# The last attention tile of a decoder layer: softmax denominators from products with ones, and turned probabilities copied by VectorE

## The chip, the core and the metric

The kernel runs on one core of a Trainium2 chip. The metric is the device time of one execution in microseconds (us); lower is better. The engines are TensorE (PE in the profile), VectorE (DVE), ScalarE (ACT), GpSimd (POOL) and SyncE (SP). Each works off its own queue of instructions in order, and they wait for one another by semaphores.

## What is computed

The reference is one decoder layer over 8 tiles of 128 tokens with 256 features: causal attention with 16 heads of 16, a cross attention over a context, and a mixture of 16 experts with a shared one. The change touches the attention of the last tile alone:

```
scores = jnp.einsum('bhqd,bhkd->bhqk', q, k) / jnp.sqrt(jnp.float32(DH))
mask = jnp.tril(jnp.ones((Sq, Sq), bool))
scores = jnp.where(mask[None, None], scores, -jnp.inf)
attn = jax.nn.softmax(scores, axis=-1)
out = jnp.einsum('bhqk,bhkd->bhqd', attn, V)
out = out.transpose(0, 2, 1, 3).reshape(Bsz, Sq, D)
out = out @ W_o.T
...
x = x + _L0_attn_ref(_layernorm(x, axis=-1), ...)
x = x + _L0_xattn_ref(_layernorm(x, axis=-1), ctx_2048, ctx_2048, ...)
x = x + _L0_ffn_ref(_layernorm(x, axis=-1), ...)
```

The cross attention sums its scores over all tiles before it goes on (`masked.sum(axis=0)`), so nothing behind the attention can be finished before the last tile has left it.

## The kernel before

All data is f32. The work on each engine is written out by hand in one block per engine, in the order in which the engine does it; waits on semaphores hold the engines together. The attention is a loop over tiles i = 0 to 7 (`B` = 8), with stages of neighbouring tiles woven into one another: while tile i goes through its softmax, tile i-1 is normalized and projected, and tiles i+1 and i+2 are prepared. In the last round, i = 7, nothing is prepared any more.

A tile's 16 heads are worked in `NC` = 4 pieces of `CH` = 4 heads; piece n = 4i + r. For the last tile these are pieces 28 to 31. A piece goes through these steps:

- `row_max(n)` (VectorE, L1206): the negated maximum of each score row.
- `exps(n)` (ScalarE, L980): four exponentials of 128x128, each with an accumulator that gives the row sums (the denominators, tile `den`). Each is followed by an instruction that reads the accumulator out. It may start only when piece n-2 has been turned, since `pr_s` has two buffers.
- `prob_transpose(n)` (TensorE, L547): turns the four heads into PSUM bank 2, of which there is one, so it waits until the copy of piece n-1 has emptied it.
- `prT_out(n)` (ScalarE, L970): copies the 128x512 of bank 2 into `prT`.
- `weigh_values(n)` (TensorE, L559): multiplies by the values, into the lower half of bank 6.

When a tile's four pieces are through, its denominators are brought to the layout of its output: `denominators` (VectorE, L1275, reciprocal of 128x16), `spread_rden` (GpSimd, L404, each repeated 16 times), `rden_transpose` (TensorE, L570, into the upper half of bank 6), `rdT_out` (ScalarE, L970, copy to `rdT`, which lies in `bxT`), and `out_normalize` (VectorE, L1287) multiplies the output by them. Then come `out_project` (TensorE, L582), `residual_attention` (VectorE, L1291), the layer norm `x1_variance` (L1189 to L1191), GpSimd's power (L393) and `x1_normalize` (L1194), and `cross_transpose` (TensorE, L594) with `x1T_out` (ScalarE, L970), which turn the tile for `cross_scores` (L603). `gates` (TensorE, L638) and `gates_out` (VectorE, L1279) are work for the cross attention that fills TensorE in the last round.

TensorE's order in the last round, i = 7, before the change: turn 27, `gates` of pair 1, turn 28, weigh 26 and 27, `gates` of pair 2, turn 29, `out_project(6)`, turn 30, weigh 28 and 29, turn 31, weigh 30 and 31, `rden_transpose(7)`, `cross_transpose(6)`, `cross_scores` of tiles 0 and 1, `out_project(7)`.

Of the kernel before, what the change touches and what calls it, by code (L numbers as in the profile page):

```python
# [17 lines left out]
T = 128  # L18
B = 8
# [11 lines left out]
CH = 4  # L31
# [71 lines left out]
def decoder_layer(nc, x, x_t, ctx_in, table, table_b, table_r, w_m, w_q, w_kv, w_out, ln_q, ln_kv, wh, wh_t, wg, wo, gn,  # L103
# [5 lines left out]
    with ctx:  # L109
        def sb(name, shape, dt=f32):  # L110
            return ctx.enter_context(nc.sbuf_tensor(name, shape, dt))
# [36 lines left out]

        kbd = sb("kbd", [128, 2, 2, 2, T])
        mean_w = sb("mean_w", [128, 128])  # L150
        xh = sb("xh", [128, 2, D])
        xT = sb("xT", [128, 2, KD, T])
        lat = sb("lat", [128, 2, QP + KP])
# [46 lines left out]
        pe_w_mean, dve_centred, dve_latents = sem("pe_w_mean"), sem("dve_centred"), sem("dve_latents")  # L200
        dve_block_hot, act_block_numbers, pool_block_numbers = sem("dve_block_hot"), sem("act_block_numbers"), sem("pool_block_numbers")

        set_ones, set_pool, set_mean = sem("set_ones"), sem("set_pool"), sem("set_mean")

        (pe_latents, pe_latents_T, pe_keys_values, pe_queries, pe_qk_T, pe_scores, pe_probs_T,
         pe_weighed, pe_rden_T, pe_attn_out, pe_x1_T, pe_cross_scores) = [sem(n) for n in (
# [2 lines left out]
        pe_gates, dve_gates, act_last_gates = sem("pe_gates"), sem("dve_gates"), sem("act_last_gates")  # L209
        pe_wh_square, pe_ctx_keys, pe_ctx_values = sem("pe_wh_square"), sem("pe_ctx_keys"), sem("pe_ctx_values")  # L210

        chain = sem("chain")
        (dve_x_var, dve_queries, dve_qk_T, dve_row_max, dve_x1, dve_x1_var,
         dve_x1_normed, dve_latents_var, dve_latents_normed, dve_attn_normed, dve_rden) = [sem(n) for n in (
# [171 lines left out]
        def _(pool):  # L386
            nc.gpsimd.memset(halfpow[:], -0.5).then_inc(set_pool, 1)
            nc.gpsimd.memset(v_s[:], 0.0).then_inc(set_pool, 1)
            pool.wait_ge(set_pool, 2)

            def rsqrt(kind, b, ready, done):
                pool.wait_ge(ready, b + 1)
# [17 lines left out]
            for i in range(B):  # L410
# [3 lines left out]
                    rsqrt_latent(i + 2)  # L414
                if tiles(i - 1):
                    rsqrt(LX1, i - 1, dve_x1_var, pool_x1_rstd)
            spread_rden(B - 1)
            rsqrt(LX1, B - 1, dve_x1_var, pool_x1_rstd)

            def rsqrt_pair(kind, q, ready, done):  # L420
# [48 lines left out]
        def _(pe):  # L469
# [61 lines left out]
            def scores(b):  # L531
# [7 lines left out]
                                  skip_group_check=True)  # L539
                last.then_inc(pe_scores, 1)  # L540

            def prob_transpose(n):
                pe.wait_ge(act_exp, n + 1)
                if n >= 1:
                    pe.wait_ge(act_probs_T, n)
                for h in range(CH):
                    last = tr(bank[2][:, h * T:(h + 1) * T], pr_s[:, n % 2, h, :], idf)  # L547
                last.then_inc(pe_probs_T, 1)

            def weigh_values(n):  # L550
                b, c = n // NC, n % NC
                pe.wait_ge(act_probs_T, n + 1)
                if c == 0:
                    pe.wait_ge(dve_attn_normed, b) if b else pe.wait_ge(act_ctx_keys, 3)
                half, par = c // 2, c % 2
                for h in range(CH):
                    v0 = (4 * half + h) * 2 * DH
                    v0 = VB - DH + v0 if par else v0
                    last = mm(bank[6][2 * DH * h:2 * DH * (h + 1), half * T:(half + 1) * T],  # L559
                              v_s[:, b % 3].rearrange("p a n -> p (a n)")[:, v0:v0 + 2 * DH], prT[:, n % PR, h, :],  # L560
                              start=c == 0, stop=c == NC - 1, skip_group_check=True)
                last.then_inc(pe_weighed, 1)

            def out_bank(b):
                return bank[3] if b < B - 1 else bank[0]
# [104 lines left out]
            for i in range(B):  # L670
# [43 lines left out]
                prob_transpose(n + 2)  # L714
                weigh_values(n)
                weigh_values(n + 1)
                if tiles(i + 1):
                    mask(i + 1, 2)
                if tiles(i - 2) and i < B - 1:
# [3 lines left out]
                    queries(i + 2)  # L723
            prob_transpose(NC * B - 1)
            weigh_values(NC * B - 2)
            weigh_values(NC * B - 1)
            rden_transpose(B - 1)
            cross_transpose(B - 2)
            cross_scores(0)
            cross_scores(1)  # L730
            out_project(B - 1)
# [237 lines left out]
        def _(act):  # L969
            copy = lambda o, i: nc.scalar.activation(o, i, ACT.Copy)  # L970

            def exps(n):
                act.wait_ge(dve_row_max, n + 1)
                if n >= 2:
                    act.wait_ge(pe_probs_T, n - 1)
                if n >= 2 * NC and n % NC == 0:
                    act.wait_ge(dve_rden, n // NC - 1)
                for h in range(CH):
                    d0 = n % NC // 2 * 8 + 2 * h + n % 2
                    last = nc.scalar.activation(pr_s[:, n % 2, h, :], score_bank(n)[:, h * T:(h + 1) * T], ACT.Exp,  # L980
                                                bias=mx[:, n % 4, h:h + 1], accum_out=den[:, n // NC % 2, d0:d0 + 1])
                last.then_inc(act_exp, 1)

            def kv_out(b):
# [70 lines left out]
            for i in range(B):  # L1055
                n = NC * i
                if tiles(i + 1):
                    kv_out(i + 1)
                if i == B - 1:
                    x1T_out(i - 2)  # L1060
                if tiles(i - 1):
                    prT_out(n - 1)
                if i == 0:
                    ctx_keys_out(1, 0)
                if i == 1:
                    ctx_values_out(1, 1)
                exps(n)
                if i == 0:
                    ctx_keys_out(1, 1)
                if tiles(i - 1):  # L1070
                    rdT_out(i - 1)
                exps(n + 1)
                prT_out(n)
                exps(n + 2)
                if i == 0:
                    ctx_values_out(1, 0)
                prT_out(n + 1)
                exps(n + 3)
                prT_out(n + 2)
                if tiles(i - 2) and i < B - 1:  # L1080
                    x1T_out(i - 2)
            prT_out(NC * B - 1)
            rdT_out(B - 1)
            x1T_out(B - 2)
            x1T_out(B - 1)


# [91 lines left out]
        def _(dve):  # L1179
# [102 lines left out]
            def out_normalize(b):  # L1282
# [3 lines left out]
                    dve.wait_ge(pe_attn_out, b - 1)  # L1286
                V.tensor_tensor(oT[:, b % 2, :, :].rearrange("p k t -> p (k t)"), bank[6][:, 0:D], rdT, ALU.mult).then_inc(dve_attn_normed, 1)  # L1287

            def residual_attention(b):
                dve.wait_ge(pe_attn_out, b + 1)  # L1290
                V.tensor_tensor(x1_s[:, b, :], bank[3 if b < B - 1 else 0][:, 0:D], x_s[:, b, :], ALU.add).then_inc(dve_x1, 1)  # L1291
# [26 lines left out]
            for i in range(B):  # L1318
                if tiles(i - 1):
                    denominators(i - 1)  # L1320
                if tiles(i + 1):
                    q_out(i + 1)
                for r in range(NC):
                    row_max(NC * i + r)
                if i == 0:
                    dve.wait_ge(ld_ln, 32)
                if tiles(i + 2):
                    latent_variance(i + 2)
                if i >= B - 2:
                    gates_out(i - (B - 2))  # L1330
                if tiles(i - 1):
                    out_normalize(i - 1)
                if i == B - 1:
                    gates_out(2)
                if tiles(i + 1):
                    qk_out(i + 1)
                if tiles(i + 2):
                    latent_normalize(i + 2)
                if tiles(i - 1):
                    residual_attention(i - 1)  # L1340
                if tiles(i + 2):
                    latents_out(i + 2)
                if tiles(i - 1):
                    x1_variance(i - 1)
                    x1_normalize(i - 1)
                if tiles(i + 3):
                    x_variance(i + 3)
            denominators(B - 1)
            out_normalize(B - 1)
            residual_attention(B - 1)  # L1350
            x1_variance(B - 1)
            x1_normalize(B - 1)
# [263 lines left out]
```

## Time and profile before

| | us |
|---|---|
| runs | 270.98, 271.16, 275.06 |
| median | 271.16 |
| the profiled execution's own time | 272.12 |
| its span, first to last instruction | 270.3 |
| granted TensorE clock, mean | 0.999 |

The profile is of one execution of 272.12 us; its span is 270.3 us, and 1.8 us lie around it. All times in the trace are counted from the span's start. A matmul of f32 data shows as more than one instruction in the trace, so that four transposes stand as x4 but four products with the values as x8; matmul ends are modelled. "idle before" is the time that an engine stood still ahead of an instruction, with the work that ended the wait.

### The profile page before, as it was taken

How to read it: one execution, taken by the hardware profiler on the slowest of the kernel's cores; microseconds unless marked ns; L12 is line 12 of the kernel's file. 1: busy time of each engine (PE TensorE's matmuls, PEld its weight loads, DVE VectorE, ACT ScalarE, POOL GpSimd, SP SyncE). 2: the span in 40 equal slices, each digit the busy share in tenths (PEclk: the TensorE clock that was granted, in tenths of full speed). 3: DMA queues.
4: the chain of work that ended last, by engine and by line, in shares of the span. 5: the costliest groups of instructions: out<-in, count | busy, mean ns of one | idle time of the engine just before them, and what ended most of it. 6: DMA issues, size and time to landing. Idle time of an engine off the chain costs nothing.

```text
span 270.3 us, 4960 instructions
## 1 busy us (share of the span) xinstructions
PE 243.6 (90%) x1518; PEld 171.4 (63%) x1518; DVE 152.1 (56%) x460; ACT 126.7 (47%) x461; POOL 91.2 (34%) x106
## 2 busy tenths in 40 slices
PE   2979886989899999998877999979999999999995
PEld 1555454556556566677656878746777777777783
DVE  1456735887888876653489748855222222222275
ACT  1143857584949586792033431602443433434330
POOL 2110101111111120101166200475677767777351
PEclk9999999999999999999999999999999999999999
DMA  7999977500000080000000300032233333344394
GB/s 212 261 316 369 366 164 165 128 2 2 1 1 2 6 299 1 4 0 2 0 0 0 132 26 0 5 78 84 82 109 97 103 93 99 113 93 108 102 362 159
DMA packets 20706, 28.02 MB, mean 104 GB/s; under 512 B 2688, under 2 KB 17674, under 8 KB 20682
## 3 DMA queue, kind: packets, MB, share of 16 engines
q1 hardware_dynamic: 16395, 18.71, 23.2%
q0 software_dynamic: 2976, 8.13, 10.3%
q10 hardware_dynamic: 1311, 0.88, 1.2%
q8 instruction: 13, 0.21, 0.3%
q14 instruction: 11, 0.09, 0.1%
HBM read 21.55 MB, written 6.16 MB: 103 GB/s over the span
## 4 chain that ended last, share of the span: by engine, by line
PE 68%; DVE 11%; DMA 6%; ACT 6%; issue 5%; POOL 1%; SPq 1%; ACTq 0%; POOLq 0%; DVEq 0%
PE bank L872 13%; PE bank L882 8%; PE bank L805 6%; PE bank L547 5%; PE bank L506 5%; ACT pr_s L980 4%; PE bank L537 3%; PE bank L559 3%; PE bank L582 3%; PE bank L855 2%; DMA x_s<-expert_out 2%; PE bank L863 2%; DVE kbd L1216 2%; PE bank L522 2%; PE bank L479 2%
## 5 line engine op out<-in xcount | busy, mean ns | idle before, releaser
L980 ACT ACTIVATE pr_s<-bank,mx 128x128 f32<-128x128 f32 x128 | 46.7, 419 | 0.0
L872 PE MATMUL bank<-gu_s,bxT 128*128 x124 | 42.1, 462 | 1.9 <-DVE bxT L1519 1.9
L1525 DVE TENSOR_TENSOR pr_s<-bank,pr_s 128x176 f32<-128x176 f32 x31 | 10.6, 341 | 49.9 <-ACT pr_s L1144 49.2
L970 ACT ACTIVATE prT<-bank 128x512 f32<-128x512 f32 (+1 forms) x63 | 32.4, 514 | 11.8 <-PE bank L547 11.2
L464 POOL DMA_INDIRECT expert_out<-by,prT x31 | 31.0, 1000 | 17.2 <-ACT by L970 10.8
L459 POOL DMA_INDIRECT qx_s<-ffn_in,prT x31 | 30.1, 973 | 13.9 <-issue 7.9
L980 ACT ACTIVATION_READ_ACCUMULATOR pr_s<-bank,mx 128x1 f32 x128 | 33.3, 260 | 0.0
L882 PE MATMUL bank<-dn_s,prT 88*128 x124 | 31.8, 380 | 0.0
L872 PEld LDWEIGHTS bank<-gu_s,bxT 128*128 128x128 f32 x124 | 21.1, 190 | 9.2 <-issue 2.6
L547 PE MATMUL bank<-tab,pr_s 128*128 128x128 f32 x128 | 20.3, 281 | 7.1 <-ACT pr_s L980 4.7
L547 PEld LDWEIGHTS bank<-tab,pr_s 128*128 128x128 f32 x128 | 13.8, 140 | 17.1 <-ACT pr_s L980 9.8
L1144 ACT ACTIVATE pr_s<-bank 128x176 f32<-128x176 f32 x31 | 9.8, 318 | 30.7 <-PE bank L872 30.7
L398 POOL TENSOR_TENSOR rs<-ve,halfpow 128x3 f32<-128x3 f32 x8 | 6.9, 861 | 49.3 <-DVE ve L1244 49.3
L970 ACT ACTIVATE by<-bank 128x256 f32<-128x256 f32 x31 | 11.9, 384 | 24.2 <-PE bank L882 22.0
L882 PEld LDWEIGHTS bank<-dn_s,prT 88*128 88x128 f32 x124 | 21.3, 190 | 2.2
L1206 DVE TENSOR_REDUCE mx<-bank 128x4 f32<-128x512 f32 x32 | 19.9, 683 | 4.1 <-PE bank L537 4.1
L805 PE MATMUL bank<-ck_s,sgu_s 128*128 128x256 f32 (+1 forms) x96 | 22.0, 380 | 0.0
L393 POOL TENSOR_TENSOR rs<-ve,halfpow 128x1 f32<-128x1 f32 x8 | 4.4, 548 | 49.2 <-DVE ve L1191 49.2
L805 PEld LDWEIGHTS bank<-ck_s,sgu_s 128*128 128x128 f32 (+1 forms) x96 | 17.1, 181 | 3.4 <-issue 0.4
L1519 DVE COPY bxT<-bank 128x256 f32<-128x256 f32 x31 | 12.9, 416 | 4.2 <-PE bank L855 4.2
L506 PE MATMUL bank<-wkv_s,ckvT 85*128 85x480 f32 x32 | 14.4, 572 | 0.5 <-ACT ckvT L1020 0.5
L855 PEld LDWEIGHTS bank<-tab,qx_s 128*128 128x128 f32 x62 | 8.6, 141 | 8.3 <-issue 4.5
(186 smaller groups left out, 424.0 us busy)
## 6 DMA issues: line engine op xcount, KB each, us to landing
gu_s<-in_w_gu SPq DMA_DIRECT2D x8, 704.0 KB, 8.9
dn_s<-in_w_dn SPq DMA_DIRECT2D x4, 704.0 KB
qx_s<-in_ctx_in SPq DMA_DIRECT2D x2, 512.0 KB, 10.3
ffn_in<-x_s SPq DMA_DIRECT2D x4, 256.0 KB, 2.6
cv_s<-expert_out SPq DMA_DIRECT2D x4, 256.0 KB, 3.2
x_s<-expert_out SPq DMA_DIRECT2D x4, 256.0 KB, 6.3
out<-x_s SPq DMA_DIRECT2D x7, 128.0 KB, 2.9
gu_s<-in_x_t SPq DMA_DIRECT2D x1, 768.0 KB, 12.7
```

The lines of the kernel that those rows point to most:

```text
L459: pool.indirect_dma_start(bx[:, i % RB, :], None, ffn_in[:], bass.IndirectOffsetOnAxis(ap=idx[:, 0, i:i + 1], axis=0)).then_inc(dma_gather ...
L464: pool.indirect_dma_start(expert_out[:], bass.IndirectOffsetOnAxis(ap=idx[:, 1, k:k + 1], axis=0), by[:, k % RB, :], None).then_inc(dma_sc ...
L506: last = mm(bank[3][:, 0:NOPE + D], ckvT[:, b % 2, k, :], wkv_s[:, k, :], start=k == 0, stop=k == 1)
L547: last = tr(bank[2][:, h * T:(h + 1) * T], pr_s[:, n % 2, h, :], idf)
L805: last = mm(shared_bank(q, c)[0:r, 2 * j * T:2 * (j + 1) * T], sgu_s[:, k, j * SI + c * 128:j * SI + c * 128 + r], xfT[:, k, 2 * q:2 * q + ...
L855: last = tr(bank[6 + i % 2][:, k * T:(k + 1) * T], bx[:, slot, k * 128:(k + 1) * 128], idf)
L872: last = mm(bank[2 + i % 2][:, 0:2 * I], bxT[:, i % 2, k, :], gu_s[:, k, bass.ds(e, 1), :], start=k == 0, stop=k == KD - 1)
L882: last = mm(bank[4 + i % 2][:, 0:D], bhT[:, i % 2, k, :], dn_s[:, k, bass.ds(e, 1), :], start=k == 0, stop=k == 1)
L970: copy = lambda o, i: nc.scalar.activation(o, i, ACT.Copy)
L980: last = nc.scalar.activation(pr_s[:, n % 2, h, :], score_bank(n)[:, h * T:(h + 1) * T], ACT.Exp, bias=mx[:, n % 4, h:h + 1], accum_out=de ...
L1206: V.tensor_reduce(mx[:, n % 4, :], score_bank(n)[:].rearrange("p (h k) -> p h k", h=CH), op=ALU.max, axis=AX.X, negate=True).then_inc(dve_ ...
L1519: V.tensor_copy(bxT[:, i % 2, :, :].rearrange("p k t -> p (k t)"), bank[6 + i % 2][:, 0:D]).then_inc(dve_block_T, 1)
```

## The change

In the last tile (pieces 28 to 31) the denominators no longer come from ScalarE's accumulators. TensorE multiplies each piece of turned probabilities by a matrix of ones as well (`sum_probs`, four products into the upper half of bank 6, in the layout of the output), and VectorE takes the reciprocal of that 128x256 straight from PSUM (`last_normalize`). So `denominators(7)`, `spread_rden(7)`, `rden_transpose(7)` and `rdT_out(7)` are gone, as are the accumulators of 16 exponentials. The copies of the turned pieces 28, 29 and 30 move from ScalarE to VectorE (`last_probs_T`); piece 31 stays on ScalarE. On TensorE `cross_transpose(6)` now stands between the products of pieces 30 and 31, and on ScalarE `x1T_out(6)` stands ahead of the copy of piece 31. GpSimd sets up the ones at the start.

```
+            nc.gpsimd.memset(ones_pad[:], 0.0).then_inc(set_pool, 1)
+            pool.wait_ge(set_pool, 3)
+            nc.gpsimd.memset(ones_pad[:, DH:2 * DH], 1.0).then_inc(set_sums, 1)
...
-            spread_rden(B - 1)
...
+            def turned_probs(n):
+                first = NC * (B - 1)
+                if n <= first:
+                    pe.wait_ge(act_probs_T, n)
+                elif n < NC * B:
+                    pe.wait_ge(dve_probs_T, n - first)
+                else:
+                    pe.wait_ge(act_probs_T, first + 1)
...
                 if n >= 1:
-                    pe.wait_ge(act_probs_T, n)
+                    turned_probs(n)
...
             def weigh_values(n):
                 b, c = n // NC, n % NC
-                pe.wait_ge(act_probs_T, n + 1)
+                turned_probs(n + 1)
...
+            def sum_probs(n):
+                c = n % NC
+                half, par = c // 2, c % 2
+                for h in range(CH):
+                    last = mm(bank[6][2 * DH * h:2 * DH * (h + 1), (KD + half) * T:(KD + half + 1) * T],
+                              ones_pad[:, 0:2 * DH] if par else ones_pad[:, DH:3 * DH], prT[:, n % PR, h, :],
+                              start=False, stop=c == NC - 1, skip_group_check=True)
+                last.then_inc(pe_last_sums, 1)
...
                 weigh_values(n)
                 weigh_values(n + 1)
+                if i == B - 1:
+                    pe.wait_ge(set_sums, 1)
+                    sum_probs(n)
+                    sum_probs(n + 1)
...
             prob_transpose(NC * B - 1)
             weigh_values(NC * B - 2)
+            sum_probs(NC * B - 2)
+            cross_transpose(B - 2)
             weigh_values(NC * B - 1)
-            rden_transpose(B - 1)
-            cross_transpose(B - 2)
+            sum_probs(NC * B - 1)
             cross_scores(0)
             cross_scores(1)
             out_project(B - 1)
...
-                    last = nc.scalar.activation(pr_s[:, n % 2, h, :], score_bank(n)[:, h * T:(h + 1) * T], ACT.Exp,
-                                                bias=mx[:, n % 4, h:h + 1], accum_out=den[:, n // NC % 2, d0:d0 + 1])
+                    if n < NC * (B - 1):
+                        last = nc.scalar.activation(pr_s[:, n % 2, h, :], score_bank(n)[:, h * T:(h + 1) * T], ACT.Exp,
+                                                    bias=mx[:, n % 4, h:h + 1], accum_out=den[:, n // NC % 2, d0:d0 + 1])
+                    else:
+                        last = nc.scalar.activation(pr_s[:, n % 2, h, :], score_bank(n)[:, h * T:(h + 1) * T], ACT.Exp,
+                                                    bias=mx[:, n % 4, h:h + 1])
...
+            x1T_out(B - 2)
             prT_out(NC * B - 1)
-            rdT_out(B - 1)
-            x1T_out(B - 2)
             x1T_out(B - 1)
...
+            def last_probs_T(n):
+                dve.wait_ge(pe_probs_T, n + 1)
+                dve.wait_ge(pe_weighed, n - PR + 1)
+                V.tensor_copy(prT[:, n % PR, :, :].rearrange("p k t -> p (k t)"), bank[2][:]).then_inc(dve_probs_T, 1)
+
+            def last_normalize(b):
+                dve.wait_ge(pe_last_sums, NC)
+                dve.wait_ge(pe_attn_out, b - 1)
+                dve.wait_ge(act_rden_T, b)
+                link(V.reciprocal(rdT, bank[6][:, KD * T:2 * KD * T]))
+                V.tensor_tensor(oT[:, b % 2, :, :].rearrange("p k t -> p (k t)"), bank[6][:, 0:D], rdT, ALU.mult).then_inc(dve_attn_normed, 1)
...
-            denominators(B - 1)
-            out_normalize(B - 1)
+            last_normalize(B - 1)
             residual_attention(B - 1)
```

VectorE's queue in the last round, from the gates of pair 1 on, before (`oT` is the normalized output of tile 6 and then of tile 7, `qx_s` the gates of pairs 1 and 2, `x_s` the residual of tile 6, `st`, `ag`, `ve` and `xb` its layer norm):

```order
L1279 TENSOR_SCALAR qx_s<-bank 128x2x256 [waits pe_gates]
L1287 TENSOR_TENSOR oT<-bank,bxT 128x256 [waits pe_attn_out,act_rden_T,pe_weighed]
L1279 TENSOR_SCALAR qx_s<-bank 128x2x256 [waits pe_gates]
L1291 TENSOR_TENSOR x_s<-bank,x_s 128x256 [waits pe_attn_out]
L1189 BN_STATS st<-x_s 128x6 [waits dve_x1]
L1190 BN_AGGR ag<-st 128x2 [waits chain]
L1191 TENSOR_SCALAR ve<-ag 128x1 [waits chain]
L1194 TENSOR_SCALAR xb<-x_s,ag,rs 128x256 [waits pe_x1_T,pool_x1_rstd]
L1275 RECIPROCAL rden<-den 128x16 [waits pool_rden_spread,act_exp]
L1287 TENSOR_TENSOR oT<-bank,bxT 128x256 [waits pe_attn_out,act_rden_T,pe_weighed]
```

The same stretch of VectorE's queue in the changed kernel, behind the gates of pair 1:

```order
L1326 COPY prT<-bank 128x512 [waits pe_weighed,pe_probs_T]
L1321 TENSOR_TENSOR oT<-bank,bxT 128x256 [waits pe_attn_out,act_rden_T,pe_weighed]
L1313 TENSOR_SCALAR qx_s<-bank 128x2x256 [waits pe_gates]
L1326 COPY prT<-bank 128x512 [waits pe_weighed,pe_probs_T]
L1337 TENSOR_TENSOR x_s<-bank,x_s 128x256 [waits pe_attn_out]
L1223 BN_STATS st<-x_s 128x6 [waits dve_x1]
L1224 BN_AGGR ag<-st 128x2 [waits chain]
L1225 TENSOR_SCALAR ve<-ag 128x1 [waits chain]
L1326 COPY prT<-bank 128x512 [waits pe_weighed,pe_probs_T]
L1228 TENSOR_SCALAR xb<-x_s,ag,rs 128x256 [waits pe_x1_T,pool_x1_rstd]
L1332 RECIPROCAL bxT<-bank 128x256 [waits act_rden_T,pe_attn_out,pe_last_sums]
L1333 TENSOR_TENSOR oT<-bank,bxT 128x256 [waits chain]
```

The copies of pieces 28, 29 and 30 stand behind the gates of pair 1, behind the gates of pair 2, and behind the residual and variance of tile 6; the 128x16 reciprocal is replaced by one of 128x256 after the last sums.

ScalarE's queue at the end of the attention before, from the copy of piece 29 on (`prT` pieces 29, 30 and 31, `bxT` the denominators, `qx_s` the turned tiles 6 and 7 for the cross scores):

```order
L970 ACTIVATE prT<-bank 128x512 [waits pe_weighed,pe_probs_T]
L980 ACTIVATE pr_s,den<-bank,mx 128x128 [waits pe_probs_T,dve_row_max]
L980 ACTIVATE pr_s,den<-bank,mx 128x128 x3
L970 ACTIVATE prT<-bank 128x512 [waits pe_weighed,pe_probs_T] x2
L970 ACTIVATE bxT<-bank 128x256 [waits dve_attn_normed,pe_rden_T]
L970 ACTIVATE qx_s<-bank 128x256 [waits pe_x1_T] x2
```

And in the changed kernel, from the exponentials of piece 30 on:

```order
L1012 ACTIVATE pr_s<-bank,mx 128x128 [waits pe_probs_T,dve_row_max]
L1012 ACTIVATE pr_s<-bank,mx 128x128 x3
L1012 ACTIVATE pr_s<-bank,mx 128x128 [waits pe_probs_T,dve_row_max]
L1012 ACTIVATE pr_s<-bank,mx 128x128 x3
L998 ACTIVATE qx_s<-bank 128x256 [waits pe_x1_T]
L998 ACTIVATE prT<-bank 128x512 [waits pe_weighed,pe_probs_T]
L998 ACTIVATE qx_s<-bank 128x256 [waits pe_x1_T]
```

The copies between the exponentials are gone, and the one copy left, of piece 31, stands behind that of the turned tile 6.

## Rows read from the trace of the kernel before

**Rows 1.** The page, chain that ended last, by engine, whole span

```profile
PE 68%; DVE 11%; DMA 6%; ACT 6%; issue 5%; POOL 1%; SPq 1%; ACTq 0%; POOLq 0%; DVEq 0%
```

**Rows 2.** The chain of waits, end of the attention: start us, us, what

```profile
116.94 0.57 PE bank L559 x16
...
122.54 0.64 PE bank L547 x4
...
123.20 0.61 ACT prT L970
...
123.85 0.42 PE bank L559 x8
...
124.86 0.89 PE bank L603 x8
125.76 1.02 PE bank L582 x4
...
126.80 0.44 DVE x_s L1291
```

**Rows 3.** Timeline of TensorE, last round: start us, us, line, [idle before <-releaser]

```profile
114.25 1.89 PE L638 MATMUL bank<-qx_s,wg_s 128*128 128x256 f32 x8
116.28 0.66 PE L547 MATMUL bank<-tab,pr_s 128*128 128x128 f32 x4
...
117.44 1.99 PE L638 MATMUL bank<-qx_s,wg_s 128*128 128x256 f32 x8
...
119.71 1.03 PE L582 MATMUL bank<-wout_s,oT 128*128 128x256 f32 x4
120.65 0.63 PE L547 MATMUL bank<-tab,pr_s 128*128 128x128 f32 x4
121.21 0.64 PE L559 MATMUL bank<-prT,v_s 128*32 128x128 f32 x16
122.54 0.63 PE L547 MATMUL bank<-tab,pr_s 128*128 128x128 f32 x4 [0.69 <-ACT prT L970]
...
124.48 0.38 PE L594 MATMUL bank<-tab,xb 128*128 128x128 f32 x2
```

**Rows 4.** Timeline of VectorE, same stretch

```profile
119.47 0.69 DVE L1279 TENSOR_SCALAR qx_s<-bank 128x512 f32<-128x512 f32 x1 [1.47 <-PE bank L638]
120.78 0.42 DVE L1291 TENSOR_TENSOR x_s<-bank,x_s 128x256 f32<-128x256 f32 x1 [0.61 <-PE bank L582]
...
121.91 0.15 DVE L1191 TENSOR_SCALAR ve<-ag 128x1 f32<-128x1 f32 x1
122.73 0.41 DVE L1194 TENSOR_SCALAR xb<-x_s,ag,rs 128x256 f32<-128x256 f32 x1 [0.66 <-POOL rs L393]
```

**Rows 5.** Timeline of ScalarE, same stretch

```profile
121.68 0.22 ACT L980 ACTIVATION_READ_ACCUMULATOR pr_s<-bank,mx 128x1 f32 x1
121.78 0.62 ACT L970 ACTIVATE prT<-bank 128x512 f32<-128x512 f32 x1
...
124.68 0.38 ACT L970 ACTIVATE bxT<-bank 128x256 f32<-128x256 f32 x1 [0.88 <-PE bank L570]
124.96 0.38 ACT L970 ACTIVATE qx_s<-bank 128x256 f32<-128x256 f32 x1
```

**Rows 6.** Groups of VectorE's instructions by shape: xcount | busy us, mean ns | idle before

```profile
L1279 DVE TENSOR_SCALAR qx_s<-bank 128x512 f32<-128x512 f32 x3 | 2.1, 692 | 1.7 <-PE bank L638 1.7
...
L1287 DVE TENSOR_TENSOR oT<-bank,bxT 128x256 f32<-128x256 f32 x8 | 3.4, 425 | 8.1 <-PE bank L559 8.1
...
L1275 DVE RECIPROCAL rden<-den 128x16 f32<-128x16 f32 x8 | 2.0, 249 | 1.6 <-ACT pr_s L980 1.6
...
L1191 DVE TENSOR_SCALAR ve<-ag 128x1 f32<-128x1 f32 x8 | 1.2, 154 | 0.3
...
L1460 DVE RECIPROCAL s<-s 128x8 f32<-128x8 f32 x1 | 0.2, 203 | 0.0
```

**Rows 7.** Busy time by stretch: us, PE, PEld, DVE, ACT, POOL, PEclk, DMA share, GB/s

```profile
145.00:150.00 5.00, 3.68 (x19) 3.00 (x20) 4.79 (x15) 1.57 (x3) 2.68 (x4) 1.00 0.15 52
```

More of the change, by code:

```diff
@@ L150, in decoder_layer @@
         mean_w = sb("mean_w", [128, 128])
+        ones_pad = sb("ones_pad", [128, 3 * DH])
         xh = sb("xh", [128, 2, D])
@@ L201, in decoder_layer @@
         dve_block_hot, act_block_numbers, pool_block_numbers = sem("dve_block_hot"), sem("act_block_numbers"), sem("pool_block_numbers")
-        set_ones, set_pool, set_mean = sem("set_ones"), sem("set_pool"), sem("set_mean")
+        set_ones, set_pool, set_mean, set_sums = sem("set_ones"), sem("set_pool"), sem("set_mean"), sem("set_sums")
         (pe_latents, pe_latents_T, pe_keys_values, pe_queries, pe_qk_T, pe_scores, pe_probs_T,
@@ L210, in decoder_layer @@
         pe_wh_square, pe_ctx_keys, pe_ctx_values = sem("pe_wh_square"), sem("pe_ctx_keys"), sem("pe_ctx_values")
+        pe_last_sums, dve_probs_T = sem("pe_last_sums"), sem("dve_probs_T")
         chain = sem("chain")
@@ L388, in _ @@
             nc.gpsimd.memset(v_s[:], 0.0).then_inc(set_pool, 1)
-            pool.wait_ge(set_pool, 2)
+            nc.gpsimd.memset(ones_pad[:], 0.0).then_inc(set_pool, 1)
+            pool.wait_ge(set_pool, 3)
+            nc.gpsimd.memset(ones_pad[:, DH:2 * DH], 1.0).then_inc(set_sums, 1)
             def rsqrt(kind, b, ready, done):
@@ L1072, in _ @@
                 exps(n + 1)
-                prT_out(n)
+                if i < B - 1:
+                    prT_out(n)
                 exps(n + 2)
@@ L1076, in _ @@
                     ctx_values_out(1, 0)
-                prT_out(n + 1)
+                if i < B - 1:
+                    prT_out(n + 1)
                 exps(n + 3)
-                prT_out(n + 2)
+                if i < B - 1:
+                    prT_out(n + 2)
                 if tiles(i - 2) and i < B - 1:
                     x1T_out(i - 2)
+            x1T_out(B - 2)
             prT_out(NC * B - 1)
-            rdT_out(B - 1)
-            x1T_out(B - 2)
             x1T_out(B - 1)
@@ L1330, in _ @@
                     gates_out(i - (B - 2))
+                if i == B - 1:
+                    last_probs_T(NC * i)
                 if tiles(i - 1):
@@ L1338, in _ @@
                     latent_normalize(i + 2)
+                if i == B - 1:
+                    last_probs_T(NC * i + 1)
                 if tiles(i - 1):
@@ L1344, in _ @@
                     x1_variance(i - 1)
+                if i == B - 1:
+                    last_probs_T(NC * i + 2)
+                if tiles(i - 1):
                     x1_normalize(i - 1)
```

## The prediction

> **What bounds the kernel now.** I read three views: the chain that ended last, then the timelines of the last attention round, then VectorE's groups. The chain is TensorE's for 68% of the span [rows 1], but that is a mean. In the last round the chain steps from engine to engine: ScalarE copies piece 30, TensorE turns piece 31 at 122.54, ScalarE copies it at 123.20, TensorE multiplies it with the values at 123.85, and out_project(7) follows at 125.76; VectorE's residual begins at 126.80 [rows 2]. From there on every step hangs on that tile. So what the change does to these two points, the turn of piece 31 (T, at 122.54) and the residual of tile 7 (R, at 126.80), goes one to one into the time: 4.26 us lie between them. The reader should also see that up to 121.21 TensorE hardly waits: the turn of piece 28 at 116.28, the gates, out_project(6), the turn of piece 30 at 120.65 and the products at 121.21 stand close to one another [rows 3]. Only ahead of T is there a wait of 0.69 us, for ScalarE's copy of piece 30 (121.78 plus 0.62) [rows 3, 5].
>
> **The change up to T.** Removed are accumulator reads on ScalarE, 0.10 us of its queue each (121.68 to 121.78), 16 of them, and three copies [rows 5]. What of this lay on the path? Turn 28 began 0.14 us after the gates of pair 1 ended (114.25 + 1.89 = 116.14) [rows 3]; shorter exponentials let it begin at once, so TensorE is 0.14 earlier. The exponentials of pieces 29 to 31 then have slack.
>
> The three copies go to VectorE, and there they queue. The 128x512 read of PSUM for the gates takes 0.69 there, against 0.62 for ScalarE's copy [rows 4 to 6]. The copy of 28 fits behind the gates of pair 1, while TensorE weighs and does gates; queued behind it is out_normalize(6), which only out_project(6) needs, at 119.71 [rows 3]. The gates of pair 2 reach VectorE at 119.47 - 0.14 = 119.33 and occupy it to 120.02; the copy of 29 ends at about 120.7, and turn 30 begins about then (120.65 before). The residual of tile 6 waits for that copy and for out_project(6) (119.71 + 1.03 - 0.14 = 120.60) [rows 3, 4], so it begins about 120.70 instead of 120.78. Its variance ends at 121.91 + 0.15 - 0.08 = 121.98 [rows 4]; only then comes the copy of 30, to 122.67 at most, or 122.53 if VectorE's instructions overlap by some 0.07, as ends and starts in ScalarE's rows do. With 0.04 of signalling, as between the end of the copy of 31 and its product [rows 2], T falls between 122.57 and 122.71; I take 122.62, that is +0.08. So 1.6 us of freed ScalarE queue buy nothing: the wait on ScalarE becomes one on VectorE. If VectorE were never late, TensorE alone would set T: its unbroken run from 116.28 to 121.21 (4.93) starts at 116.14, and 16 passes with values take 0.57 and 16 with ones, of the same shape and moving data, 0.57 [rows 2, 3], so 122.21, or -0.33. Between -0.33 and +0.17 I stay near the queue's sum, as every one of its waits has a row. The sums of 28 and 29 are thus hidden in TensorE's wait ahead of T; should products with ones cost double, the 0.57 more would pass that cover by some 0.2 us. GpSimd's two small memsets lie in the first microseconds, long before its first other work.
>
> **From T to R.** Before: 4.26 us. Now, in order:
> - TensorE: turn 31, 0.56 (start to start, 120.65 to 121.21); weigh 30 and its sums, 0.57 together; cross_transpose(6), 0.38 [rows 2, 3].
> - ScalarE: it meets x1T_out(6) first, which waits for that transpose. 0.03 signalling and 0.28 of queue (124.68 to 124.96) [rows 5]. Then the copy of 31, 0.61 with its lead [rows 2]. Before, this copy ran right behind the turn.
> - TensorE: 0.04, then weigh 31, 0.29, and its sums, 0.42 with the pipe's end [rows 2]; 0.06 to VectorE.
> - VectorE: the reciprocal of 128x256, then the product, 0.42 [rows 6], with 0.02 and 0.10 of signalling.
> - TensorE, which now stands idle before out_project(7): 1.10 for its own 1.02 and the pipe's start [rows 2], and 0.02 to R.
>
> Without the reciprocal this is 0.56 + 0.57 + 0.38 + 0.03 + 0.28 + 0.61 + 0.04 + 0.29 + 0.42 + 0.06 + 0.42 + 0.02 + 0.10 + 1.10 + 0.02 = 4.90 us. What is removed (transposes of the denominators, ScalarE's copy of them) is already out of that list; the reciprocal of 128x16 and GpSimd's spreading ran beside the turn of 31 and were free. cross_scores of tiles 0 and 1 run beside VectorE's reciprocal. cross_scores of tiles 2 to 6 stay behind out_project(7) and beside tile 7's layer norm, as before.
>
> **The reciprocal.** No row shows 256 elements. One of 16 takes 249 ns and one of 8 takes 203 ns: 46 / 8 = 5.75 ns per element, on a base of 203 - 46 = 157 ns, just what a one-element operation takes (154) [rows 6]. So 0.157 + 256 x 0.00575 = 1.63 us. From below, a 256-element multiplication takes 0.42 us; from above, 16 times the row of 16 is 3.98 us. I take 1.63, as both rows of the same operation give it. The Trainium skill, VectorE: DVE Perf Modes, "First, the fixed hardware budget", says that Reciprocal is an iterative divide with a repeat count of 8. Read as eight cycles per element, that would be an estimate of 2.3 us where the rows give 1.63, and 274.2 in the end; it is a rival below, worked out from rows.
>
> From T to R: 4.90 + 1.63 = 6.53, +2.27; with +0.08 the sum is +2.35 us. On the profiled execution's own 272.12 that is 274.5; that execution lies 0.96 above the median of the runs, 271.16, on which the changed kernel should show 273.5, 0.9% slower.
>
> **The rivals.**
> - *The reciprocal is an operation like any other* (0.42): +2.35 - 1.21 = +1.14, 272.3. For it: all other 256-element rows. Against it: 16 elements already cost 249 ns where 154 is the floor.
> - *It takes eight steps per element.* Other operations need (425 - 154) / 255 = 1.06 ns per element [rows 6]; eight times that is 8.5 ns, 2.33 us in all, so +3.05, 274.2. Against it: 8 and 16 elements would lie 68 ns apart, not 46.
> - *Not slower: the freed ScalarE and the missing round over GpSimd, TensorE and ScalarE are worth more than they look.* T comes at 122.21 (-0.33), and the way from T to R costs nothing more: 270.8. It decides only if reciprocal and order on ScalarE together cost less than 0.33 us. Against it: the cheapest prices above leave -0.33 + (4.90 + 0.42 - 4.26 = 1.06) = +0.73, and ScalarE's order puts the copy of 31 behind a transpose that comes later than that copy now starts.
> - *Slower by more than the limit: TensorE's clock falls.* TensorE will stand idle for about 1.5 us before out_project(7). If the granted clock then fell from 2.4 to 1.2 GHz, each microsecond of TensorE's work on the path would cost another; it takes 3.1 us of such work beside my +2.35 to pass 2%, and ten microseconds as busy as those of rows 7 (2 x 3.68 = 7.4) would give 280.9. Against it: between 145 and 150 TensorE is busy for 3.68 of 5 us, so idle for 1.3, and the granted clock is 1.00, its upper level [rows 7].
>
> **How the numbers follow.** My forecast has 0.62, the cheap reciprocal 0.13, the eight steps 0.13, not slower 0.06, the clock 0.03, and 0.03 are for what I don't see. The range takes in both ends of the reciprocal's likely price with those of VectorE's queue: from 272.3 - 0.4 = 271.9 to 274.2 + 0.1, and since the measured median may lie up to 0.96 above the one shown, as the profiled execution does, 275.2. A measurement of this kernel tells about 2%, 5.4 us, from no change. Faster by that much would need nearly half of the last round to vanish: 0.01. Slower by it: the clock, or a reciprocal beyond even its upper bound: 0.04. Within: 0.95.
>
> **What would show it.** In the changed profile the 128x256 RECIPROCAL should take about 1.6 us, with a product of 0.42 behind it. Turn 31 should wait for VectorE's copy (not ScalarE's) and start about as long after the gates of pair 2 as before. ScalarE should stand idle before x1T_out(6), with the copy of 31 behind it, and the gap from T to R should be 6.5 us instead of 4.26. I am wrong if T moves by over 0.4 us, if the reciprocal takes under 1 us, or if a stage behind R changes its length.

## The result, and the profile after

| | before | after |
|---|---|---|
| median of 42 runs, us | 273.76 | 275.48 |
| lowest and highest, us | 270.22, 276.16 | 272.51, 279.35 |
| the profiled execution's own time, us | 272.12 | 278.53 |
| its span, us | 270.3 | 276.7 |
| its mean granted TensorE clock | 0.999 | 0.975 |

The ratio after to before is 1.0072, 95% interval 1.0046 to 1.0097: 0.7% slower, and within 2%. Runs more than 1.5% above the fastest of their kernel are left out of this ratio. The predicted 273.5 us and its range up to 275.2 lie below the measured median of 275.48. Note that the median of before had itself moved: 271.16 over the three runs shown, 273.76 over 42.

The two profiles must not be subtracted as wholes. The span grew by 6.4 us, of which only 2.35 us lie in the last attention round. The busy time by stretch, after (us, busy PE, PEld, DVE, ACT, POOL, then the granted clock, DMA share and GB/s):

```profile
0.00:20.00 20.00, 13.66 (x32) 7.41 (x33) 7.23 (x29) 3.89 (x7) 3.61 (x10) 0.88 0.96 265
...
112.00:140.00 28.00, 24.11 (x226) 18.48 (x224) 16.55 (x42) 9.11 (x33) 2.73 (x5) 1.00 0.01 1
...
180.00:200.00 20.00, 17.83 (x68) 11.96 (x67) 8.16 (x25) 3.70 (x12) 11.12 (x12) 0.83 0.23 67
```

The clock was 0.88 in the first 20 us and 0.83 between 180 and 200, and 1.00 in the stretch that holds the whole change. In the profile of before each of the three stretches has 1.00. So I measure inside the stretch, between three marks: **G**, the first product of the gates of pair 1; **T**, the turn of piece 31; **R**, the residual of tile 7. From G to R the granted clock is 1.00 in the profile of before, of after and of every experiment but one, the doubled reciprocal, where it falls ahead of R. Before, G is at 114.25 [rows 3], T at 122.54 and R at 126.80 [rows 2]. The chain of waits after, from the gates of pair 2 on VectorE to R (start us, us, what):

```profile
121.00 0.03 DVE qx_s L1313
...
121.61 0.68 DVE prT L1326
122.29 0.01 issue
122.31 0.44 DVE x_s L1337
...
123.53 0.70 DVE prT L1326
124.23 0.14 issue
124.36 0.63 PE bank L560 x4
124.99 0.36 PE bank L572 x8
125.35 0.22 PE bank L582 x8
125.56 0.38 PE bank L617 x2
...
125.97 0.02 ACT qx_s L998
125.99 0.26 issue
126.25 0.60 ACT prT L998
126.85 0.04 issue
126.89 0.43 PE bank L572 x8
127.32 0.26 PE bank L582 x8
...
127.61 1.77 DVE bxT L1332
129.37 0.02 issue
129.40 0.43 DVE oT L1333
129.83 0.04 issue
129.88 1.15 PE bank L605 x4
...
131.04 0.44 DVE x_s L1337
```

It reads like a list of the change. VectorE takes the gates of pair 2 (L1313), copies piece 29, does tile 6's residual (L1337) and only then copies piece 30. This copy (L1326, 123.53) ends 0.14 us before the turn of piece 31 at 124.36; piece 30 is weighed (L572) and summed (L582), tile 6 is turned (L617), ScalarE drains that first (`qx_s`) and only then copies piece 31; its products and sums follow; then the reciprocal (`bxT`, L1332), 1.77 us long, the product (`oT`), out_project(7) (L605) and R at 131.04.

The same stretch by engine: TensorE (start us, us, line, what, [idle before <-releaser]).

```profile
116.14 1.89 PE L661 MATMUL bank<-qx_s,wg_s 128*128 128x256 f32 x8
...
122.44 0.63 PE L560 MATMUL bank<-tab,pr_s 128*128 128x128 f32 x4 [0.17 <-DVE prT L1326]
...
124.36 0.63 PE L560 MATMUL bank<-tab,pr_s 128*128 128x128 f32 x4 [0.28 <-DVE prT L1326]
...
126.89 0.43 PE L572 MATMUL bank<-prT,v_s 128*32 128x128 f32 x8 [0.96 <-ACT prT L998]
...
129.88 1.13 PE L605 MATMUL bank<-wout_s,oT 128*128 128x256 f32 x4 [1.25 <-DVE oT L1333]
```

Here the first row is G. TensorE waits for VectorE's copy at T where it waited for ScalarE's [rows 3], then 0.96 for ScalarE and 1.25 for the product behind the reciprocal. ScalarE after:

```profile
125.97 0.38 ACT L998 ACTIVATE qx_s<-bank 128x256 f32<-128x256 f32 x1 [3.33 <-PE bank L617]
126.25 0.59 ACT L998 ACTIVATE prT<-bank 128x512 f32<-128x512 f32 x1
```

ScalarE stood idle for 3.33 us, although piece 31 had been turned at 124.99: its queue held another tile's copy first.

| | G to T | T to R | G to R |
|---|---|---|---|
| before | 8.29 | 4.26 | 12.55 |
| after | 8.22 | 6.68 | 14.90 |
| difference | -0.07 | +2.42 | +2.35 |
| predicted | +0.08 | +2.27 | +2.35 |

The rest of the longer span lies outside: 1.89 us more before G (116.14 instead of 114.25) and 2.16 more behind R (145.66 instead of 143.50), where the stretches with the lower clock are. Rows of TensorE there, after:

```profile
15.09 3.54 PE L509 MATMUL bank<-wkv_s,ckvT 85*128 85x480 f32 x4 [0.89 <-DMA wkv_s<-in_w_kv]
...
185.00 2.01 PE L900 MATMUL bank<-gu_s,bxT 128*128 x4 [1.14 <-DVE bxT L1571]
```

The change itself lengthens neither part: in the experiments below a changed kernel with the clock at 1.00 reaches G at 113.30 (ScalarE's order), and one needs 142.99 us behind R (copies on ScalarE). Nor is all of the time before G clock: the kernel with only the copies had 1.00 there too and reached G at 115.50, because one transfer (`bxT<-in_wh_t`) landed 7.1 us behind its issue, where it took 4.8 in the profiles of before and after.

### The profile page after: what moved, and what is told of

Its sections match the earlier page's. It is cut to its first block, busy times and chain, and to the rows that moved or that the text cites. A ratio compares the mean times of both kernels' runs of the same rounds, so it can differ in the third digit from the quotient of the medians.

```text
span 276.7 us, 5000 instructions
## 1 busy us (share of the span) xinstructions
PE 249.5 (90%) x1548; PEld 175.6 (63%) x1548; DVE 155.2 (56%) x463; ACT 123.6 (45%) x441; POOL 91.2 (33%) x107
## 4 chain that ended last, share of the span: by engine, by line
PE 72%; DVE 11%; DMA 5%; issue 4%; ACT 4%; SPq 1%; POOL 1%; ACTq 0%; POOLq 0%
PE bank L900 14%; PE bank L910 10%; PE bank L833 8%; PE bank L509 5%; PE bank L560 5%; DMA wkv_s<-in_w_kv 4%; PE bank L572 3%; PE bank L540 3%; ACT pr_s L1009 3%; PE bank L605 3%; PE bank L883 3%; PE bank L891 3%; DVE kbd L1250 2%; PE bank L531 2%; PE bank L525 2%
## 5 line engine op out<-in xcount | busy, mean ns | idle before, releaser
L900 PE MATMUL bank<-gu_s,bxT 128*128 x124 | 44.2, 481 | 1.7 <-DVE bxT L1571 1.7
L1009 ACT ACTIVATE pr_s<-bank,mx 128x128 f32<-128x128 f32 x112 | 40.9, 423 | 0.0
L998 ACT ACTIVATE prT<-bank 88x256 f32<-88x256 f32 (+1 forms) x60 | 30.6, 510 | 11.5 <-PE bank L560 10.4
L1009 ACT ACTIVATION_READ_ACCUMULATOR pr_s<-bank,mx 128x1 f32 x112 | 29.6, 265 | 0.0
L900 PEld LDWEIGHTS bank<-gu_s,bxT 128*128 128x128 f32 x124 | 21.9, 197 | 9.5 <-issue 3.3
L509 PE MATMUL bank<-wkv_s,ckvT 85*128 85x480 f32 x32 | 16.1, 629 | 0.9 <-DMA wkv_s<-in_w_kv 0.9
L883 PEld LDWEIGHTS bank<-tab,qx_s 128*128 128x128 f32 x62 | 9.2, 150 | 9.1 <-issue 5.4
```

The costliest lines, as they stand in the source:

```text
L509: last = mm(bank[3][:, 0:NOPE + D], ckvT[:, b % 2, k, :], wkv_s[:, k, :], start=k == 0, stop=k == 1)
L883: last = tr(bank[6 + i % 2][:, k * T:(k + 1) * T], bx[:, slot, k * 128:(k + 1) * 128], idf)
L900: last = mm(bank[2 + i % 2][:, 0:2 * I], bxT[:, i % 2, k, :], gu_s[:, k, bass.ds(e, 1), :], start=k == 0, stop=k == KD - 1)
```

## The experiments

Each kernel is the changed one with the edit shown, unless before is named. Where a run is one execution its total says little, so those verdicts go by the three marks: pieces that an edit leaves alone repeat to within 0.03 us. The single executions took, in the order in which they stand here, 273.47, 274.44, 275.07, 275.94, 273.10, 272.63 and 280.83 us.

**ScalarE's order.** Is it the order of two copies that makes ScalarE late?

```
-            x1T_out(B - 2)
             prT_out(NC * B - 1)
+            x1T_out(B - 2)
```

> The changed kernel with one edit on ScalarE: the copy of piece 31 ahead of the copy of the turned tile 6. Counted from the turn of piece 31 (T) to the residual of tile 7 (R), the changed kernel takes 6.68 us. Theory (the order on ScalarE is one of two terms on the path): the copy of 31 starts right behind the turn, at T + 0.66, TensorE reaches the product of 31 at about T + 1.36 instead of T + 2.53, so T to R is 5.51 (-1.17). Rival (TensorE or VectorE is late anyway, the order costs nothing): 6.68. T itself, counted from the first product of the gates of pair 1, stays at 8.22 by both.

G to T stayed 8.22, T to R fell to 5.65, 1.03 less. ScalarE's rows:

```profile
122.18 0.60 ACT L998 ACTIVATE prT<-bank 128x512 f32<-128x512 f32 x1 [2.38 <-PE bank L560]
123.13 0.38 ACT L998 ACTIVATE qx_s<-bank 128x256 f32<-128x256 f32 x1 [0.34 <-PE bank L617]
```

The copy of piece 31 now starts right behind its turn (121.52 plus 0.63), and the other copy, moved behind it, holds nobody up. The order is worth 1.03 us; the gain that I expected, 1.17, was 0.14 too large: the copy ends at 122.78, but TensorE is in the turn of tile 6 until 123.09.

**The reciprocal.** Here it is replaced by a copy, so the reciprocal itself is left out.

```
-                link(V.reciprocal(rdT, bank[6][:, KD * T:2 * KD * T]))
+                link(V.tensor_copy(rdT, bank[6][:, KD * T:2 * KD * T]))
```

> The changed kernel with a plain copy in place of the 128x256 reciprocal; it leaves the reciprocal out, all else as it is. Theory (the reciprocal is on the path with its whole length): 1.77 becomes about 0.42, T to R falls from 6.68 to 5.33, and nothing else in the round moves. Rival (cross scores of tiles 0 and 1, which run beside the reciprocal, take its place): they end 1.0 us behind the last sums, so T to R would stop at about 5.6.

T to R was 5.35, 1.33 less than after: the copy took 0.42 where the reciprocal takes 1.76, and the difference went to the end whole. VectorE's row:

```profile
125.86 0.42 DVE L1332 COPY bxT<-bank 128x256 f32<-128x256 f32 x1 [2.93 <-PE bank L582]
```

Next, the same reciprocal in two halves, the sums of pieces 28 and 29 in another bank (1), so that its half can be done early:

```
...
-                dve.wait_ge(pe_last_sums, NC)
+                dve.wait_ge(pe_last_sums, 2)
...
-                link(V.reciprocal(rdT, bank[6][:, KD * T:2 * KD * T]))
+                V.reciprocal(rdT[:, 0:T], bank[1][:, 0:T])
+                dve.wait_ge(pe_last_sums, NC)
+                link(V.reciprocal(rdT[:, T:2 * T], bank[6][:, (KD + 1) * T:(KD + 2) * T]))
```

> The changed kernel with the sums of pieces 28 and 29 in another bank of PSUM, so that VectorE takes their 128x128 reciprocal in its idle time, and only the half of pieces 30 and 31 is left for the end. Theory (reciprocal time goes by elements, 0.157 + 0.0063 us each, and the earlier half is hidden): 0.96 us are left on the path, T to R 5.87 (-0.81). Rival (most of the 1.77 is a fixed cost or comes from reading PSUM behind TensorE): two instructions of well over 1 us, T to R 6.3 or more.

T to R was 5.89, 0.79 less. VectorE's rows:

```profile
124.38 0.95 DVE L1332 RECIPROCAL bxT<-bank 128x128 f32<-128x128 f32 x1
127.40 0.96 DVE L1334 RECIPROCAL bxT<-bank 128x128 f32<-128x128 f32 x1 [2.07 <-PE bank L583]
```

The first half fits into time in which VectorE had nothing to do; behind it are still 2.07 us of idle time. With these there are four sizes from which to read the price of an element. VectorE's groups after (count | busy us, mean ns | idle before):

```profile
L1332 DVE RECIPROCAL bxT<-bank 128x256 f32<-128x256 f32 x1 | 1.8, 1756 | 2.9 <-PE bank L582 2.9
L1309 DVE RECIPROCAL rden<-den 128x16 f32<-128x16 f32 x7 | 1.7, 249 | 1.6 <-ACT pr_s L1009 1.6
...
L1512 DVE RECIPROCAL s<-s 128x8 f32<-128x8 f32 x1 | 0.2, 203 | 0.0
```

From 16 to 256 elements it is (1756 - 249) / 240 = 6.3 ns per element, not 5.75; the 128-element halves lie on the same line, (950 - 249) / 112 = 6.3.

**Where the copies run.** The copies of 28 to 30 go back to ScalarE, still without accumulators:

```
...
                 exps(n + 1)
-                if i < B - 1:
-                    prT_out(n)
+                prT_out(n)
...
-                if i == B - 1:
-                    last_probs_T(NC * i)
...
```

> The changed kernel with the copies of pieces 28 to 30 back on ScalarE, exponentials still without accumulators. Theory (VectorE's queue keeps T where it was, ScalarE's would not): T, counted from the first product of the gates of pair 1, falls from 8.22 to about 7.75, where TensorE's own work ends, and T to R stays 6.68. Rival (T is set by TensorE or by the exponentials): 8.2.

G to T was 7.61, T to R 6.71. TensorE's rows at T:

```profile
123.85 0.62 PE L576 MATMUL bank<-prT,ones_pad 128*32 128x128 f32 x16
124.40 0.66 PE L554 MATMUL bank<-tab,pr_s 128*128 128x128 f32 x4
```

The turn of piece 31 (second row) has no wait any more; TensorE sets T alone. VectorE's queue thus held T back by 0.61. Against before T comes 0.68 earlier (7.61 - 8.29), where the prediction had given TensorE alone only 0.33.

Then only the copies: the denominators as before (accumulators, GpSimd, TensorE, ScalarE), with before's order on TensorE and ScalarE, and the three copies on VectorE.

```
...
-                    if n < NC * (B - 1):
+                    if n < NC * B:
...
-            last_normalize(B - 1)
+            denominators(B - 1)
+            out_normalize(B - 1)
```

> The kernel before with one half of the change alone: VectorE copies pieces 28, 29 and 30, while the denominators come from ScalarE's accumulators on the old way. Counted from the first product of the gates of pair 1 to T and from T to R, the kernel before has 8.29 and 4.26 us. Theory (VectorE's queue replaces ScalarE's and gains nothing; the loss is all in the denominators): T at 8.2 to 8.5, T to R 4.26. Rival (the copies on VectorE are part of the loss behind T, as VectorE or ScalarE is late there): T to R 4.8 or more.

G to T 8.58, T to R 4.26, in a run of 273.10 us. TensorE's row at T:

```profile
124.08 0.63 PE L561 MATMUL bank<-tab,pr_s 128*128 128x128 f32 x4 [0.72 <-DVE prT L1323]
```

So the copies alone cost 0.29, ahead of T, and all of the loss between T and R belongs to the denominators and the order that came with them.

All three repairs together (copies back, ScalarE's order, early half; the edits are those above):

> The changed kernel with three repairs together: copies of pieces 28 to 30 on ScalarE, the copy of piece 31 ahead of the turned tile 6, and the reciprocal of the first half in VectorE's idle time. If the three terms found alone (T -0.61, order -1.03, half a reciprocal -0.79) add up, T is at 7.61 and T to R at 4.86, 12.47 in all, against 14.90 of the changed kernel and 12.55 of the kernel before: the products with ones would then be no worse than the old way, and no better. If they get in each other's way (ScalarE's copies late behind the exponentials, TensorE's order), the sum stays above 12.9.

G to T 7.61, T to R 4.88, G to R 12.49. The three single gains, 0.61, 1.03 and 0.79, are 2.43, and 14.90 - 2.43 = 12.47: they add up. By these sums no two of them would reach before's 12.55. Even with all three the result is only 0.06 below it: 0.68 is gained up to T, and 0.62 given back between T and R (4.88 against 4.26).

**TensorE's clock.** A second reciprocal of the same data, for nothing but its time:

```
                 link(V.reciprocal(rdT, bank[6][:, KD * T:2 * KD * T]))
+                link(V.reciprocal(rdT, bank[6][:, KD * T:2 * KD * T]))
```

> The changed kernel with the 128x256 reciprocal done twice, one after the other. Theory (all of it is on the path, one to one): T to R 6.68 + 1.79 = 8.47. Rival for the whole time (a longer idle stretch of TensorE ahead of out_project(7) halves its clock): the granted clock behind that stretch, up to 140 us, below 1.00; by the theory it stays 1.00 there, though TensorE then stands idle for some 3 us.

T to R was 9.41, 2.73 more than after, although the second reciprocal took 1.76 like the first. TensorE's row:

```profile
131.03 2.07 PE L605 MATMUL bank<-wout_s,oT 128*128 128x256 f32 x4 [3.04 <-DVE oT L1334]
```

and the busy time by stretch:

```profile
128.00:131.00 3.00, 0.00 (x0) 0.00 (x0) 2.91 (x3) 0.00 (x0) 0.00 (x0) 0.82 0.00 0
131.00:134.00 3.00, 2.97 (x10) 2.61 (x11) 0.82 (x2) 0.00 (x0) 0.00 (x0) 0.50 0.00 0
134.00:137.00 3.00, 3.00 (x17) 3.00 (x17) 0.78 (x4) 0.00 (x0) 0.54 (x1) 0.54 0.00 0
```

TensorE stood idle for 3.04 us, and its granted clock went to 0.50, the 1.2 GHz level: out_project(7) took 2.07 us instead of 1.13. The changed kernel's 1.25 us of idle time at this place left it at 1.00. My rival of the falling clock is a real mechanism; the change stops short of it.

**Why before's runs differ.** The median of before had moved by 2.6 us, and two kernels tried the theory that TensorE's idle gaps in the first 20 us decide it: eight products that nobody reads fill them, in before and in after (the changed lines are the same).

```
             pe.wait_ge(ld_identity, 16)
+            fill(bank[5], 6)
             latent_transpose(0)
             ctx_keys(0, 1)
+            fill(bank[5], 2)
```

> The kernel before with eight products more on TensorE, whose result nobody reads, in the two gaps of its start (12.9 to 14.4 us and 15.7 to 16.3 us of the trace of before). Question: why do the runs of one kernel lie between 270 and 276 us? The runs with a mean granted clock of 0.999 or 1.000 lie at 271, those with 0.981 to 0.987 at 274 to 275, and in profiles of the second kind the clock is at its lower level for some microseconds behind these gaps. Theory (the gaps at the start decide it): with the gaps filled most runs have a mean clock of 0.993 or more, and their median falls from about 274.0 to 271.0 to 272.0. Rival (the clock falls for reasons outside these gaps): the runs spread as before, median 273.5 to 274.5.

Before with filled gaps: 272.70 us median of 12 runs, beside 271.67 for 29 runs of before; ratio 0.9981 (0.9937 to 1.0026). The theory is not confirmed. In its profile TensorE waits for the weights' transfer instead and the clock falls there (rows of TensorE, then of busy time):

```profile
16.27 1.85 PE L510 MATMUL bank<-wkv_s,ckvT 85*128 85x480 f32 x4 [1.50 <-DMA wkv_s<-in_w_kv]
```

```profile
12.00:16.00 4.00, 2.62 (x16) 1.76 (x15) 2.84 (x13) 1.69 (x5) 0.86 (x1) 1.00 1.06 272
16.00:20.00 4.00, 3.73 (x12) 2.52 (x13) 0.81 (x3) 0.27 (x1) 0.00 (x0) 0.75 0.94 297
```

> The changed kernel with the same eight products in the gaps at the start. Theory (its loss lies in the last attention round, the spread at the start): its median falls to 273.3 to 274.3, some 2.35 us above that of the kernel before with filled gaps. Rival (the change makes the clock fall more often, elsewhere): the distance grows beyond 3 us, and the granted clock between 112 and 140 us falls below 1.00 in its profile.

After with filled gaps: 274.84 us, ratio to before 1.0080 (1.0040 to 1.0119), 2.14 us above its twin. G to T 8.22 and T to R 6.69, as in after. Its median did not fall to the expected 273.3 to 274.3, but the size of the change stands in another set of runs, with the start altered. Its profile also answers the theory: the clock was 1.00 through the whole start and fell elsewhere (to 0.50 between 48 and 50 us, for one). The stretches (busy time), and TensorE's row ahead of the first fall:

```profile
16.00:20.00 4.00, 3.91 (x17) 2.27 (x16) 1.27 (x5) 1.63 (x4) 0.52 (x1) 1.00 0.97 279
...
40.00:60.00 20.00, 17.28 (x145) 11.78 (x141) 13.71 (x44) 12.45 (x56) 1.95 (x4) 0.91 0.45 106
...
140.00:180.00 40.00, 36.47 (x225) 29.32 (x224) 31.32 (x93) 14.27 (x28) 13.20 (x13) 0.96 0.08 27
```

```profile
45.93 0.66 PE L564 MATMUL bank<-tab,pr_s 128*128 128x128 f32 x4 [2.08 <-ACT pr_s L1015]
```

The same wait of 2.08 us stands in the profiles of before and of after, and there the clock stayed at 1.00 behind it. So the start is not the only place, and one and the same wait is followed by the lower clock in one execution and not in another.

**A better before?** The experiments say that what counts behind T is the order. In before, VectorE's reciprocal of the denominators is moved ahead of x1_normalize(6), their transpose goes to bank 1 between the products of pieces 30 and 31, and out_project(7) ahead of the scores of tile 1:

```
...
             weigh_values(NC * B - 2)
-            weigh_values(NC * B - 1)
             rden_transpose(B - 1)
+            weigh_values(NC * B - 1)
             cross_transpose(B - 2)
             cross_scores(0)
-            cross_scores(1)
             out_project(B - 1)
-            for b in range(2, B - 1):
+            for b in range(1, B - 1):
                 cross_scores(b)
...
```

> The kernel before, with its denominators taken earlier in place of the change: VectorE takes the 128x16 reciprocal of tile 7 ahead of the layer norm of tile 6, TensorE turns the spread denominators between the products of pieces 30 and 31 into a free bank, ScalarE copies them from there, and out_project(7) stands ahead of cross scores of tile 1. Theory (the small reciprocal belongs off the path, and what is left of the old way behind the last product can be hidden too): T as before at 8.29, T to R 4.26 - 0.85 = 3.4, total 11.7, so some 0.3% faster than before. Rival (TensorE or ScalarE is busy there anyway): T to R 4.2, the same.

G to T 8.29 as before, T to R 3.51: 0.75 us saved in the round. The total, 272.44 us over 12 runs beside 274.01 over 17 of before, has a ratio of 0.9971 (0.9922 to 1.0020), which does not exclude no gain at all.

The same with the start filled as above, and four more unread products ahead of the first expert block:

> The kernel before with early denominators (12.55 to 11.80 us in the last round, 0.75 less), the filled gaps at the start, and four such products ahead of the first expert block, where TensorE stood idle for 1.15 us. If the gains add up, its median is 270.3 to 271.3 and it beats the kernel before (about 274.0 in this chip's usual mix of runs) by about 1%. If the fillings buy nothing, it stays at 272.4 to 273.5, as without them.

T to R 3.51 again; 271.41 us median over 12 runs, one of which took 500.91, beside 271.67; ratio 0.9960 (0.9915 to 1.0005), where I had expected about 1%. All twelve had a mean clock of at least 0.990, where 17 of before's 29 did. The gain is plain in the trace and not settled in the total.

## Why the prediction was wrong

**The step that failed** is the last one of the sum: "that execution lies 0.96 above the median of the runs, 271.16, on which the changed kernel should show 273.5", with "the measured median may lie up to 0.96 above the one shown" for the range. The term for the base was mis-sized: the median of before over 42 runs is 273.76, 2.60 above the three shown, not at most 0.96. The third of those three, 275.06, lay 3.90 above their median and should have been in the range. For the 42 runs themselves no clock is on record. In 46 other runs of before, measured beside the last experiments, the time goes with TensorE's mean granted clock, and so it does in 44 runs of after:

| mean granted clock | before: runs, median us | after: runs, median us |
|---|---|---|
| 0.999 and above | 17, 271.21 | 13, 273.26 |
| 0.990 to 0.998 | 6, 271.48 | 6, 274.74 |
| 0.984 to 0.989 | 11, 273.92 | 18, 276.12 |
| below 0.984 | 12, 274.82 | 7, 278.53 |

At full clock the distance is 273.26 - 271.21 = 2.05 us; in the other rows it is 2.20 to 3.71, but these mix executions whose clock fell at different places. Two of the three runs shown of before lie at the full clock's times, most later runs don't. The 46 runs come from two chips, 17 and 29: at full clock their medians agree (271.13 and 271.23), over all runs they don't (274.01 and 271.67). So the clock is the likely reason why the base moved; for the 42 runs it is not shown. What decides in which runs the clock falls stays open too: in the profile of after it fell behind waits of TensorE of 1.41 and 0.89 us at the start, in that of before-with-filled-gaps behind one of 1.50, while before's own profile has a wait of 1.46 followed by 0.53 there and kept 1.00, as it did behind the 2.08 at 45 us.

**The size of the change** was forecast at +2.35 us, 0.9%; it is +2.35 between G and R, and the measured 0.7% (0.5 to 1.0) holds it. That the two agree to 0.01 us is luck, because two errors cancel:

- *G to T, +0.08 predicted, -0.07 measured.* That VectorE's queue would take the place of ScalarE's was right. The turn of piece 28 came 0.30 earlier, not 0.14. The copy of piece 30 began 7.39 us behind G, not 7.73: the gates of pair 2 reached VectorE 4.86 behind G and not 5.08, and the other 0.12 are overlaps of VectorE's instructions. Against that, TensorE started 0.14 behind the copy's end, not 0.04.
- *T to R without the reciprocal, 4.90 predicted, 6.68 - 1.77 = 4.91 measured.* This holds term by term, to within 0.07: 0.28 for the other copy on ScalarE, 0.43 for the product, 1.16 instead of 1.12 for out_project(7) to R.
- *The reciprocal, 1.63 predicted, 1.77 measured.* The mechanism, a price per element, was right, the price was 6.3 ns and not 5.75: two rows 46 ns apart are a short lever for 256 elements.
- *Order on ScalarE:* the list had it, and the swap shows its price, 1.03 us.
- *"Hidden" sums of pieces 28 and 29:* so they are while VectorE is late; without that wait TensorE sets T, 0.68 earlier than before.

**The rivals.** The cheap reciprocal falls (1.76 against 0.42). Eight steps per element at 8.5 ns fall too, at 6.3. The Trainium skill, VectorE: DVE Perf Modes, "First, the fixed hardware budget", has the divide repeated eight times; taken as eight steps of 1.06 ns that does not agree with the measured 6.3 ns, which is about six of them. Not slower: that took all three repairs at once. The clock: shown at 3.04 us of idle time, absent at 1.25.

One of my signs of being wrong, a stage behind R that changes its length, did appear (+2.16 us). It goes with a granted clock of 0.83 between 180 and 200 us; with 1.00 there the changed kernel with its copies on ScalarE, whose way from T to R is as long as after's (6.71 against 6.68), needed 274.1 - 131.11 = 142.99 behind R, and the copies-only kernel 271.3 - 128.34 = 142.96, no more than before's 143.50.

## What to carry to other kernels

Predict a change against marks inside the stretch that it touches, and put the base in the range with the whole spread of the runs shown: three runs that span 4 us do not fix a median to 1 us. When work moves to another engine, walk in order through every queue that the change touches: here the work saved on ScalarE and GpSimd was lost to one copy ahead of another on ScalarE (1.03 us) and to a reciprocal that had been done on 16 elements beside other work and is now done on 256 with everything waiting for it (1.33 us over a plain copy). What waits for the last tile should be split, so that the part that is ready runs while the engine is idle.

## What the runs showed that I had not expected

- The reciprocal's price grows by about 6.3 ns with each element per partition, on a base of some 0.15 us (worked out from these rows): 203 ns for 8, 249 for 16, 0.95 us for 128 and 1.76 for 256, where a 256-element copy or product takes 0.42.
- An idle stretch of 3.04 us on TensorE cost 0.94 us on the following out_project alone; the scores behind it ran at half clock too, until about 137 us.
- Runs of one and the same kernel lie 3.6 us apart, in step with the clock that they were granted (medians of 271.21 and 274.82 in the table), more than the change itself.
- The same wait of TensorE, 2.08 us at about 45 us, was followed by the lower clock in one execution (after with filled gaps) and by no fall in others (before, after).
